# Attention over an adjacency mask in split fp32: the values' bias moved from the key and value prologue to the epilogue, with the prologue's order changed

**Profile.** How to read it: one execution, slowest core, us unless ns; L and a number is a source line. 1 busy time by engine, 2 the same in 40 slices (tenths; PEclk the granted TensorE clock), 3 DMA queues, 4 the chain that set the end, 5 groups by cost and what they waited for, 6 DMA issues and landing times. The chain is left out here.

```text
span 849.8 us, 16149 instructions
## 1 busy us (share of the span) xinstructions
PE 824.1 (97%) x6726; PEld 813.9 (96%) x6726; DVE 666.0 (78%) x790; ACT 369.4 (43%) x476; POOL 335.4 (39%) x264
## 2 busy tenths in 40 slices
PE   7999989999999999999999999999999999999985
PEld 6898989999999999999999999999999999999974
DVE  5854687787887878797888788787878787887883
ACT  5533024444443444443443544434444444443473
POOL 5500514444343544343543434453434444343431
PEclk9999999999999999999999999999999999999998
DMA  8277211111112011211111120211121111211011
GB/s 289 87 248 265 81 61 37 48 51 44 63 41 68 25 57 53 61 50 57 51 62 46 49 63 20 72 43 56 51 63 46 61 51 44 64 38 58 12 50 37
DMA packets 49797, 57.89 MB, mean 68 GB/s; under 512 B 4544, under 2 KB 39488, under 8 KB 49728
## 3 DMA queue, kind: packets, MB, share of 16 engines
q1 hardware_dynamic: 49456, 56.64, 21.1%
q10 hardware_dynamic: 272, 0.26, 0.1%
HBM read 44.24 MB, written 12.65 MB: 67 GB/s over the span
## 5 line engine op out<-in xcount | busy, mean ns | idle before, releaser
L629 PE MATMUL s_ps<-q_in,k_hi 128*128 128x256 f32 x2048 | 373.2, 282 | 1.3 <-PEq L109 1.3
L629 PEld LDWEIGHTS s_ps<-q_in,k_hi 128*128 128x128 f32 x2048 | 315.8, 188 | 1.4 <-issue 1.4
L661 PE MATMUL o_ps<-v_hi,p_hi 128*128 128x258 f32 x1024 | 292.8, 286 | 5.4 <-POOL p_lo L872 4.3
L663 PE MATMUL o_ps<-v_hi,p_lo 128*128 128x258 f32 x1024 | 289.3, 283 | 0.0
L629 PE MATMUL s_ps<-q_in,k_lo 128*128 128x256 f32 x1024 | 288.8, 282 | 0.0
L662 PE MATMUL o_ps<-v_lo,p_hi 128*128 128x256 f32 x1024 | 288.2, 281 | 0.0
L813 ACT ACTIVATE ring<-ring 128x1024 f32<-128x1024 f32 x128 | 135.8, 1061 | 336.6 <-DVE ring L720 336.6
L864 POOL MEMSET ring<- 128x1024 f32 x128 | 121.8, 956 | 390.6 <-PE o_ps L663 335.3
L687 DVE COPY_PREDICATED ring<-mask_in,s_ps 128x1024 f32<-128x1024 uint8 x128 | 170.8, 1334 | 113.5 <-PE s_ps L629 113.5
L661 PEld LDWEIGHTS o_ps<-v_hi,p_hi 128*128 128x128 f32 x1024 | 193.8, 189 | 6.8 <-POOL p_lo L872 5.3
L662 PEld LDWEIGHTS o_ps<-v_lo,p_hi 128*128 128x128 f32 x1024 | 194.0, 189 | 0.0
(11 more groups left out here) (103 smaller groups left out, 554.2 us busy)
## 6 DMA issues: line engine op xcount, KB each, us to landing
mask_in<-in_mask SPq DMA_DIRECT2D x128, 128.0 KB, 2.1
self_values<-e_out SPq DMA_DIRECT2D x16, 260.0 KB, 2.5
e_in<-self_values SPq DMA_DIRECT2D x16, 260.0 KB, 2.7
stage<-in_xT SPq DMA_DIRECT2D x8, 512.0 KB, 7.1
stage<-in_mxT SPq DMA_DIRECT2D x8, 512.0 KB, 4.1
queries<-q_out SPq DMA_DIRECT2D x16, 256.0 KB, 3.0
q_raw<-queries SPq DMA_DIRECT2D x16, 256.0 KB, 3.1
mx_in<-in_mx SPq DMA_DIRECT2D x16, 256.0 KB, 3.3
```

The source lines that it names most:

```text
L629: last = nc.tensor.matmul(s_ps[:, j % 2, QB * k:QB * (k + 1)], a[:, c, at], q_in[:, b % 2, h, c], start=(n == 0), stop=(n == len(steps) - 1))
L661: nc.tensor.matmul(o[:, 0:VW], p_hi[:, p % 2, at], v_hi[:, tile], start=first, stop=False)
L663: last = nc.tensor.matmul(o[:, 0:VW], p_lo[:, p % RING, at], v_hi[:, tile], start=False, stop=final)
```

**Starting point.**

| quantity | value |
|---|---|
| median of three runs | 852.78 us |
| profiled execution, its own time | 851.7 us |
| span of the profiled execution | 849.8 us |
| TensorE busy | 824.1 us (97%) |
| VectorE busy | 666.0 us (78%) |
| ScalarE busy | 369.4 us (43%) |
| GpSimd busy | 335.4 us (39%) |
| granted TensorE clock over the span | 0.996 of full speed |

**Task.**

```python
x_bar = jnp.mean(x, axis=0, keepdims=True)
lQ = masked_x @ Wlq;  lK = x @ Wlk;  lV = x @ Wlv + blv
gQ = masked_x @ Wgq;  gK = x_bar @ Wgk;  gV = x_bar @ Wgv + bgv
es = masked_x @ Wes;  eV = masked_x @ Wev + bev
local_scores = jnp.where(adj, lQ @ lK.T * scale, -1e9)
global_scores = gQ @ gK.T * scale
max_score = max(rowmax(local_scores), global_scores, es)
le, ge, ee = exp(local_scores - max_score), exp(global_scores - max_score), exp(es - max_score)
denom = sum(le) + ge + ee
res = le / denom @ lV + ge / denom * gV + ee / denom * eV
out = layernorm(x + maximum(res, masked_x))
```

**Patch.**

- The values are made without `blv`. ScalarE rounds them straight from PSUM, 4 tiles at a time, and VectorE subtracts straight from PSUM; `v_raw` and the additions into it are gone. `v_ps` holds two whole pieces (four banks instead of two), and `q_ps` now lies in its first half.
- `blv` is subtracted from the biases of the self values and of the global value, and the epilogue adds `blv` times the softmax's denominator to each block of rows (two new VectorE instructions for each of the 16 blocks).
- The low parts of the keys: one 128-row half on VectorE, the other on GpSimd, for pieces 1 to 7.
- The first piece of x is loaded, rounded and subtracted in two halves of 256 rows, with its sum from a VectorE reduction of its own.
- Of the weights only `Wlv` is loaded ahead of x's pieces 1 to 3; the others and the biases come behind later pieces.
- The product for `mm` stands one piece earlier in TensorE's order, and the global token's products are spread differently around the last piece's values; in the first piece of queries, both query products come ahead of the self values.

```diff
-        v_ps = pb("v_ps", [P, 2, 2, D], own)
-        q_ps = pb("q_ps", [P, DC, LW], own)
+        v_ps = pb("v_ps", [P, 2, LW // P, D], own)
+        q_ps = v_ps[:, 0].rearrange("p (c k) d -> p c (k d)", c=DC)
...
-            weights = {0: [(blv[:], wide("blv"), blv_in)],
-                       1: [(wlq[:], square("WlqT"), lqk_in), (wlk[:], square("WlkT"), lqk_in)],
-                       3: [(wgk[:], square("Wgk"), global_in), (wgq[:], square("WgqT"), global_in)],
-                       4: [(wgv[:], square("Wgv"), global_in), (wev[:, :, ES:EW], square("Wev"), self_in)],
-                       5: [(bgv[:], wide("bgv"), global_in), (wev[:, 0, 0:1], w["Wes"][0:P, :], self_in),
-                           (wev[:, 1, 0:1], w["Wes"][P:D, :], self_in), (bev[:, ES:EW], wide("bev"), self_in)]}
-            for i in range(NL):
-
+            for n in range(2):
+                half = slice(QB * n, QB * (n + 1))
+                sp.dma_start(stage[:, 0, :, half], xs[:, 0, :, half]).then_inc(first_staged[n], 16)
+            weights = {3: [(wlq[:], square("WlqT"), lqk_in), (wlk[:], square("WlkT"), lqk_in)],
+                       4: [(wgk[:], square("Wgk"), global_in), (wgq[:], square("WgqT"), global_in)],
+                       5: [(wgv[:], square("Wgv"), global_in), (wev[:, :, ES:EW], square("Wev"), self_in)],
+                       6: [(wev[:, 0, 0:1], w["Wes"][0:P, :], self_in), (wev[:, 1, 0:1], w["Wes"][P:D, :], self_in)],
+                       7: [(bgv[:], wide("bgv"), global_in), (bev[:, ES:EW], wide("bev"), self_in), (blv[:], wide("blv"), blv_in)]}
+            for i in range(1, NL):
                 if i == XS:
-                    sp.wait_ge(first_low, DC)
+                    sp.wait_ge(first_low, 2)
+                    sp.wait_ge(first_summed, 1)
                 if i > XS:
-                    sp.wait_ge(key_lo, DC * (i - XS))
+                    sp.wait_ge(key_lo, i - XS)
+                    sp.wait_ge(far_key_lo, i - XS)
                 sp.dma_start(stage[:, i % XS], xs[:, i]).then_inc(x_staged[i % XS], 16)
...
             def keys_high(i):
-                act.wait_ge(x_staged[i % XS], 16 * (i // XS + 1))
+                act.wait_ge(x_staged[i % XS], 16 * (i // XS + (i % XS > 0)))
                 for c in range(DC):
                     nc.scalar.activation(k_hi[:, c, LW * i:LW * (i + 1)], stage[:, i % XS, c], ACT.Copy,
                                          accum_out=x_sum[:, c, i:i + 1]).then_inc(key_hi, 1)
 
             def values_high(i):
-                for n in range(VP):
-                    t = VP * i + n
-                    act.wait_ge(v_added, t + 1)
-                    nc.scalar.activation(v_hi[:, 2 * t:2 * t + 2, 0:D], v_raw[:, n], ACT.Copy).then_inc(v_hi_done, 1)
-
-            keys_high(0)
-            act.wait_ge(wlv_in, 16)
-            nc.scalar.activation(wlv_hi[:], wlv[:], ACT.Copy).then_inc(wlv_split, 1)
+                act.wait_ge(v_made, i + 1)
+                nc.scalar.activation(v_hi[:, LT * i:LT * (i + 1), 0:D], v_ps[:, i % 2], ACT.Copy).then_inc(v_hi_done, 1)
+
+            for n in range(2):
+                half = slice(QB * n, QB * (n + 1))
+                act.wait_ge(first_staged[n], 16)
+                nc.scalar.activation(k_hi[:, :, half], stage[:, 0, :, half], ACT.Copy).then_inc(key_hi, 1)
+                if n == 0:
+                    act.wait_ge(wlv_in, 16)
+                    nc.scalar.activation(wlv_hi[:], wlv[:], ACT.Copy).then_inc(wlv_split, 1)
             for i in range(1, NL):
                 keys_high(i)
-                if i >= 2:
-                    values_high(i - 2)
-            values_high(NL - 2)
+                if i >= AHEAD:
+                    values_high(i - AHEAD)
             act.wait_ge(mm_made, 1)
             nc.scalar.activation(mm_hi[:], m_ps[:], ACT.Copy, scale=SCALE).then_inc(mm_hi_done, 1)
+            for i in range(NL - AHEAD, NL - 1):
+                values_high(i)
...
-                for c in range(DC):
-                    pool.wait_ge(key_hi, DC * i + c + 1)
-                    at = slice(LW * i, LW * (i + 1))
-                    nc.gpsimd.tensor_tensor(k_lo[:, c, at], stage[:, i % XS, c], k_hi[:, c, at], ALU.subtract).then_inc(key_lo, 1)
+                pool.wait_ge(key_hi, DC * (i + 1))
+                at = slice(LW * i, LW * (i + 1))
+                nc.gpsimd.tensor_tensor(k_lo[:, 1, at], stage[:, i % XS, 1], k_hi[:, 1, at], ALU.subtract).then_inc(far_key_lo, 1)
...
-            for c in range(DC):
-                dve.wait_ge(key_hi, c + 1)
-                nc.vector.tensor_tensor(k_lo[:, c, 0:LW], stage[:, 0, c], k_hi[:, c, 0:LW], ALU.subtract).then_inc(first_low, 1)
-            dve.wait_ge(wlv_in, 16)
-            dve.wait_ge(wlv_split, 1)
-            nc.vector.tensor_tensor(wlv_lo[:], wlv[:], wlv_hi[:], ALU.subtract).then_inc(wlv_split, 1)
-
-            def add_bias(t, n):
-
-                dve.wait_ge(v_made, t + 1)
-                if inner(t - VP):
-                    dve.wait_ge(v_hi_done, t - VP + 1)
-                    dve.wait_ge(v_lo_done, t - VP + 1)
-                nc.vector.tensor_tensor(v_raw[:, n], v_ps[:, n], blv[:].unsqueeze(1).broadcast_to([P, 2, D]),
-                                        ALU.add).then_inc(v_added, 1)
-
-            def values_low(t, n):
-                dve.wait_ge(v_added, t + 1)
-                dve.wait_ge(v_hi_done, t + 1)
-                at = slice(2 * t, 2 * t + 2)
-                nc.vector.tensor_tensor(v_lo[:, at], v_raw[:, n], v_hi[:, at, 0:D], ALU.subtract).then_inc(v_lo_done, 1)
-
-            def piece_values(i):
-                for n in range(VP):
-                    t = VP * i + n
-                    add_bias(t, n)
-                    if inner(t - 1):
-                        values_low(t - 1, (n - 1) % VP)
+            for n in range(2):
+                half = slice(QB * n, QB * (n + 1))
+                dve.wait_ge(key_hi, n + 1)
+                nc.vector.tensor_tensor(k_lo[:, :, half], stage[:, 0, :, half], k_hi[:, :, half], ALU.subtract).then_inc(first_low, 1)
+                if n == 0:
+                    dve.wait_ge(wlv_in, 16)
+                    dve.wait_ge(wlv_split, 1)
+                    nc.vector.tensor_tensor(wlv_lo[:], wlv[:], wlv_hi[:], ALU.subtract).then_inc(wlv_split, 1)
+            nc.vector.tensor_reduce(x_sum[:, :, 0], stage[:, 0], AX, ALU.add).then_inc(first_summed, 1)
+
+            def keys_low(i):
+                dve.wait_ge(key_hi, DC * i + 1)
+                at = slice(LW * i, LW * (i + 1))
+                nc.vector.tensor_tensor(k_lo[:, 0, at], stage[:, i % XS, 0], k_hi[:, 0, at], ALU.subtract).then_inc(key_lo, 1)
+
+            def values_low(i):
+                dve.wait_ge(v_hi_done, i + 1)
+                at = slice(LT * i, LT * (i + 1))
+                nc.vector.tensor_tensor(v_lo[:, at], v_ps[:, i % 2], v_hi[:, at, 0:D], ALU.subtract).then_inc(v_lo_done, 1)
...
-            dve.wait_ge(blv_in, 16)
-            for i in range(NL - 2):
-                piece_values(i)
-
+            for i in range(1, NL - 1):
+                keys_low(i)
+                if i >= AHEAD:
+                    values_low(i - AHEAD)
+            keys_low(NL - 1)
             dve.wait_ge(key_hi, DC * NL)
+            dve.wait_ge(first_summed, 1)
             nc.vector.tensor_reduce(x_bar[:], x_sum[:], AX, ALU.add).then_inc(mean_made, 1)
             dve.wait_ge(mean_made, 1)
             nc.vector.tensor_scalar(x_bar[:], x_bar[:], 1.0 / N, None, ALU.mult).then_inc(mean_made, 1)
             dve.wait_ge(mean_made, 2)
             nc.vector.tensor_copy(x_wide[:], x_bar[:].unsqueeze(2).broadcast_to([P, DC, P])).then_inc(mean_made, 1)
-            piece_values(NL - 2)
+            values_low(NL - 1 - AHEAD)
             dve.wait_ge(mm_hi_done, 1)
             nc.vector.scalar_tensor_tensor(mm_lo[:], m_ps[:], SCALE, mm_hi[:], ALU.mult, ALU.subtract).then_inc(mm_split, 1)
+            for i in range(NL - AHEAD, NL - 1):
+                values_low(i)
             dve.wait_ge(g_key_made, 1)
             nc.vector.tensor_copy(g_key[:], g_ps[:, 0:DC]).then_inc(g_key_in, 1)
-            add_bias(VT - 2, 0)
-            values_low(VT - 3, 1)
-            dve.wait_ge(g_score_made, 1)
+            rows_low(0, 0)
+            dve.wait_ge(g_val_made, 1)
             dve.wait_ge(self_in, 64)
             nc.vector.tensor_scalar(wev[:, :, 1:2], g_ps[:, 2:2 + DC].unsqueeze(2), SCALE, None,
                                     ALU.mult).then_inc(g_score_in, 1)
-            rows_low(0, 0)
-            add_bias(VT - 1, 1)
-            values_low(VT - 2, 0)
             dve.wait_ge(wev_split, 1)
             dve.wait_ge(g_score_in, 1)
             nc.vector.tensor_tensor(wev_lo[:], wev[:], wev_hi[:], ALU.subtract).then_inc(wev_split, 1)
-            values_low(VT - 1, 1)
-            dve.wait_ge(g_val_made, 1)
+            values_low(NL - 1)
+            dve.wait_ge(blv_in, 16)
             dve.wait_ge(global_in, 64)
```

(124 more changed lines are left out.)

**Effect.** Run time stayed within half a per cent, down by 0.43%.

The changed kernel takes 849.2 us (median of seven runs, 848.47 to 849.8) against 852.56 us for the kernel before (median of seven, 851.45 to 855.5): a ratio of 0.9957, 95% interval 0.9945 to 0.9969. The profiled execution took 849.54 us; its span is 847.8 us, against 849.8 us for the profiled execution of the kernel before.

The account below looks back on a forecast made before the run. The prediction took TensorE, working in program order, to bound the kernel, so prologue gains are kept: 4.8 us gained less 0.9 us added leaves 3.9 us, and 852.8 - 3.9 is 848.9 us, range 847.0 to 851.2.

Parts of the forecast that it names:

- 4.8 us of gain in the prologue: Values stage: earlier start about 1.2 us, second piece's wait about 1.1, six pieces 2.1, waits around the global token about 0.4.
- 0.9 us of cost at the end: Behind the last block: the epilogue's two added instructions, 0.44 us each, lie on the chain and cost 0.9 us.
- GpSimd's 3.3 us a piece: Values stage before the change: GpSimd's low parts of the keys, 2 x 1.65 us a piece, hold TensorE.
- the halving of its work: Values stage: GpSimd is left 1.65 us a piece, so a piece falls to TensorE's 2.9 to 3.0 us.
- 0.7 + 1.25 us a piece for VectorE: Values stage after the change: VectorE's work falls from 3.1 us a piece to about 0.7 + 1.25 us.
- the earlier start: First piece of the values: starts about 1.2 us earlier, as only half a piece is wanted.
- the second piece's wait: Second piece of the values: its extra wait, about 1.1 us, goes, since x no longer queues behind other weights.
- six pieces that save 0.3 to 0.4 us each: Values stage: each of six pieces gets 0.3 to 0.4 us shorter, 2.1 us in all.
- The last piece with the global token's products: End of the prologue: the waits around the global token save about 0.4 us.
- hidden elsewhere: Inside the attention: the epilogue's added instructions should be hidden, VectorE being busy 78% of the span against TensorE's 97%.
- the case of a slower kernel: PSUM round holds TensorE, longer merge delays the drain's low parts: gains 1.5 us, costs 2 us, 853.3 us; slower 0.04.

**Why the prediction was right on the time, and which of its steps failed.**

The forecast was 848.9 us (847.0 to 851.2), 3.9 us faster; measured are 849.2 against 852.56 us, 3.4 us faster. It set 4.8 us of gain in the prologue against 0.9 us of cost at the end. The profiled executions show 4.0 and 2.0 us; in two variants whose first matmuls ran at full rate (all low parts of the keys back on GpSimd; no bias in the epilogue), the gain in the prologue was 4.7 and 4.9 us. So the gain had the right size, on partly wrong grounds, and the cost was put at less than half. The traces thus give 2.7 to 2.9 us at full rate, and 2.0 us for the two profiled executions, of which the changed kernel's, with a span of 847.8 us, is one of its two longest of seven.

The rest of the 3.4 us goes with the clock. Of 41 executions of the kernel before that were recorded beside the experiments, 21 had a mean granted clock of 0.992 or 0.993 and a median span of 850.9 us, and 20 had 0.994 to 0.996 and a median span of 850.1 us. The seven of the changed kernel all had 0.995 or 0.996, and a median span of 847.4 us. Between executions of like clock the gain is 2.7 us, as in the traces; some 0.7 us come from executions with a lower clock that only the kernel before had. Why it had them isn't shown, as the one traced execution of it is not among them. The forecast had no such term, so that its nearness to the measured time, 0.3 us, is in part luck: a cost that was 1.1 us too small was offset in part by this.

**The main cause.** TensorE works in order and is nearly full from the values on, so that its first score, 87.87 us before and 83.85 us after, carries the gain to the end: the 128 steps of scores took 712.6 and 712.7 us. Two parts of the change carry most of it, and they need each other. One is that the values no longer pass through an SBUF buffer on VectorE. The other is that x is loaded ahead of the weights. With the old load order put back into the changed kernel it took 852.08 us, 2.9 us of the gain gone; in its trace the second piece started at 12.02 us, 1.9 us later than in the changed kernel without the epilogue's bias, which ran at full rate, and then took 1.5 us longer, at a granted clock of 0.50 from 12 to 15 us. So the 2.9 us is the price of late data and of a slow clock together. With the new load order alone in the kernel before it took 851.77 us, ratio 0.9997 (0.9988 to 1.0007), no gain: the second piece came 1.4 us earlier, but VectorE then held TensorE at 4.0 us a piece. A third part, the first piece of x taken in two halves, is smaller: with that piece whole again the changed kernel took 850.71 us, 1.5 us more, of which the trace shows 0.5 to 0.7 us at the first score. The path of the values wasn't tried by itself, nor were the four PSUM banks that came with it (two before) or the new places of the product for `mm` and of the global token's products; how what is left divides among them stays open.

**What paced the values.** The forecast took GpSimd's 3.3 us a piece for the limit and the halving of its work for the cure. The limit was right (pieces of 3.4 us, released by GpSimd) and the cure was wrong. With the halving alone in the kernel before, it took 858.41 us, 5.8 us slower, with pieces of 4.61 us released by VectorE, whose queue had got the other half. With all of GpSimd's work given back to it in the changed kernel, it took 849.36 us, and the pieces kept 2.88 us. What changed is how long the work takes. In the kernel before, one GpSimd subtraction took 1.28 us as long as VectorE had no subtraction of two SBUF operands to do, and 1.75 us beside such subtractions; the 1.65 us of the forecast is the mean of both. In the changed kernel with all of this work on GpSimd, where one of VectorE's two operands comes from PSUM, it took 1.29 us throughout. VectorE paid too: its subtraction of 512 columns from SBUF took 0.86 us in the mean, and 1.07 us with the early loads, where the same form takes 0.69 us with GpSimd idle; for as many columns read from PSUM it took 0.61 us (1225 ns for 1,024). In the changed kernel itself GpSimd's instruction took 1.68 us in the mean, beside VectorE's own half of the keys, without harm as there is one in a piece. So the two engines hold each other up, and without the buffer in SBUF even GpSimd's whole work, 2 x 1.29 us, fits under TensorE's 2.88 us a piece. The forecast's 0.7 + 1.25 us a piece for VectorE was right: 0.68 and 1.23 us. The Trainium skill, SBUF — State Buffer, section "Who interferes with whom", has the rule: a VectorE instruction with two SBUF inputs contends with a GpSimd instruction that reads SBUF; one with a single SBUF input, outside the 2-port modes, does not. The traces agree: beside GpSimd's work VectorE's addition from PSUM stayed at 0.68 to 0.69 us in every kernel that has it.

**The first piece.** The forecast had 1.2 us for the earlier start and 1.1 us for the second piece's wait, 2.3 us in all. The second piece started 1.08 us earlier in the profiled execution (12.29 to 11.21 us). Its first 18 matmuls ran 0.21 us apart instead of 0.12. In the changed kernel without the epilogue's bias, whose prologue is the same, they ran at 0.12 and the second piece started at 10.09 us, 2.2 us earlier than before. So the sum was right at full rate, and the slow matmuls took 1.1 us of it. Its two parts were not quite as forecast: the new load order alone brought the second piece from 12.29 to 10.89 us, 1.4 us, and the halves of the first piece brought it from 10.90 us (changed kernel, first piece whole) to 10.09, 0.8 us, as the earlier start counts only as far as the second piece's low parts are there. The spans of the changed kernel's seven runs are 846.7 to 847.8 us, with the profiled one among the two longest; whether the shorter ones had no slow matmuls isn't shown, since only one was traced.

**Pieces and global token.** The forecast had six pieces that save 0.3 to 0.4 us each, 2.1 us. From the start of the second piece to that of the sixth were 13.57 us before; after, four pieces at 2.88 us are 11.5 us: that saves 2.05 us, 0.5 us a piece. From the start of the second piece to that of the eighth it is 21.94 us before and 19.80 after, 2.1 us, so the sum was right, in fewer pieces. The last piece with the global token's products took 5.85 us before (34.23 to 40.08) and 5.09 after (31.01 to 36.10): 0.76 us, where 0.4 us was forecast.

**The cost.** The two added VectorE instructions were priced at 0.9 us at the very end, and hidden elsewhere; their push on the drain was named only in the case of a slower kernel. Taken out, the kernel took 847.2 us, 2.0 us less. The tail fell from 10.7 to 9.8 us, as forecast, and the stretch between the last score and the last product from 40.6 to 39.5 us. That second part is the term that the forecast's sum lacked. In that stretch TensorE waits for low parts, and a shift of scores in VectorE's queue stood 1.05 us further back, behind the epilogue of the last block but one. Through the steady attention they were hidden, as said: 712.7 us with them and without.

**What to carry to other kernels.**

Before work is moved off an engine because it came last, ask whether its instructions are long of themselves: the same GpSimd subtraction took 1.29 or 1.75 us by what VectorE read beside it, and where VectorE read from PSUM instead of a copy in SBUF, halving GpSimd's work brought nothing more (849.36 us without, 849.2 with). Earlier loads pay only once the engines behind them can keep the pace (nothing alone, 2.9 us lost when they were undone in the changed kernel). And VectorE time that is hidden in the steady state is paid wherever the pipeline runs empty: two instructions of 0.88 us together cost 0.9 us in the tail and 1.1 us in the drain.

**What the runs showed of the hardware.**

- TensorE's start is not the same in each execution. In six of eight traces the first values' matmuls ran 0.12 us apart from the first on, in the changed kernel the first 18 ran 0.21 apart, with the keys' low parts split in the kernel before the first 15; all had the same ten warm-up matmuls on zeros from 1.24 us and idled 0.6 to 2.6 us behind them. With the old load order in the changed kernel the first piece ran at full rate and the second, behind 2.21 us of idle time, at half: the granted clock was 0.50, the level of 1.2 GHz, from 12 to 15 us, and 1.00, that of 2.4 GHz, from 16 us. With the split alone it was 0.50 from 8 to 11 us. For the changed kernel the clock's rows read 1.00 all the same, but its trace holds no record of the clock before 10.45 us, where the spacing changes; so that its half rate is read from the spacing of the matmuls, which is the surer sign. The Trainium skill, TensorE: Matmul & The Clock Gate, Part 1, says that the number of slow matmuls at the start varies from run to run; these traces agree (18 in the changed kernel, none in the one without the epilogue's bias, whose prologue is the same).
- Where a VectorE subtraction of two SBUF operands and a GpSimd subtraction meet, the one that starts second is the longer in these traces. With the split alone GpSimd's started first, at 21.13 us, and took 1.27 us; VectorE's started at 21.68 and took 1.27 us instead of 0.68. In the changed kernel VectorE's started first, at 13.61 us, and took 0.68 us; GpSimd's started at 13.73 and took 1.72 us instead of 1.29. That is how an earlier load alone could slow a stage: it moved the wait from GpSimd (1,647 to 1,448 ns) to VectorE (858 to 1,067 ns), which had little time to spare (it was busy for 6.47 of the 7 us from 18 to 25 us in the kernel before).
- Two scalar-tensor-tensor instructions of 128x256 with SBUF operands took 0.88 us at the end, and 2.69 to 2.88 us in the drain, where GpSimd's low part of 2.7 us ran beside them. The pair that meets GpSimd pays, whichever it is: the merge's without the bias, the bias's with it.
